# Two-layer gated block with attention on one core: batch and window loops written out, and the 682 gated columns cut as 5 x 114 + 112

### Which function is being tuned?

```python
h = _layernorm(x) * (1 + ca) + sa
x = x + ga * attn(h)          # 16 heads, keys and queries of 1024 rows
h = _layernorm(x) * (1 + cb) + sb
x = x + gb * ffn(h)           # two layers, below
```

```python
HID = int(DIM * 4 * 2 / 3)    # 682
h = h @ w1 + b1               # 256 -> 2 * 682
a, g = jnp.split(h, 2, axis=-1)
h = a * jax.nn.gelu(g, approximate=False)
x = x + h @ w2 + b2           # 682 -> 256
```

### What was edited?

All five programs become straight: `periods` and `windows` are Python loops, every wait has a constant, and the branches and register instructions are gone. The order of the work within a batch and a turn is the same. The 682 columns become five chunks of 114 and one of 112, still six, in w1, w2, their biases, ACT's GELU and DVE's product; the load of w2 and of the biases is cut accordingly.

```diff
-FC = -(-HID // P)
-FR = HID - (FC - 1) * P
+FW = 114
+FC = -(-HID // FW)
+FR = HID - (FC - 1) * FW
...
-            def pair(i, more):
-                with eng.Fori(1, NT - 1) as t:
-                    step(i, t, i * NT + t)
-                step(i, NT - 1, i * NT + (NT - 1))
-                if more:
-                    step(i + 1, 0, i * NT + NT)
-            with eng.Fori(0, PAIRS - 1) as i:
-                pair(i, True)
-            pair(PAIRS - 1, False)
+            for it in range(1, PAIRS * NT):
+                step(it // NT, it % NT, it)
...
-            batch(0, True, False)
-            with eng.Fori(1, B - 1) as b:
-                batch(b, False, False)
-            batch(B - 1, False, True)
+            for b in range(B):
+                batch(b, b == 0, b == B - 1)
...
-                    load_f(w2_sb[:, l, 0:FC - 1], w2[l, 0:(FC - 1) * P].rearrange("(k p) n -> p k n", p=P))
-                    load_f(w2_sb[0:FR, l, FC - 1], w2[l, (FC - 1) * P:HID])
+                    load_f(w2_sb[0:FW, l, 0:FC - 1], w2[l, 0:(FC - 1) * FW].rearrange("(k p) n -> p k n", p=FW))
+                    load_f(w2_sb[0:FR, l, FC - 1], w2[l, (FC - 1) * FW:HID])
...
-                        cc, rows = m % FC, P if m % FC < FC - 1 else FR
-                        col = (HID if m < FC else 0) + cc * P
+                        cc, rows = m % FC, FW if m % FC < FC - 1 else FR
+                        col = (HID if m < FC else 0) + cc * FW
```

More of the change, by code:

```diff
@@ L490, in _ @@
                     load_f(w1_sb[:, l], w1[l].rearrange("(k p) n -> p k n", p=P))
-                    load_f(w2_sb[:, l, 0:FC - 1], w2[l, 0:(FC - 1) * P].rearrange("(k p) n -> p k n", p=P))
-                    load_f(w2_sb[0:FR, l, FC - 1], w2[l, (FC - 1) * P:HID])
+                    load_f(w2_sb[0:FW, l, 0:FC - 1], w2[l, 0:(FC - 1) * FW].rearrange("(k p) n -> p k n", p=FW))
+                    load_f(w2_sb[0:FR, l, FC - 1], w2[l, (FC - 1) * FW:HID])
                     for n in range(2):
                         o = n * HID
-                        load_f(b1_sb[:, l, n, 0:FC - 1], b1[l, o:o + (FC - 1) * P].rearrange("(k p) -> p k", p=P))
-                        load_f(b1_sb[0:FR, l, n, FC - 1:FC], b1[l, o + (FC - 1) * P:o + HID].unsqueeze(1))
+                        load_f(b1_sb[0:FW, l, n, 0:FC - 1], b1[l, o:o + (FC - 1) * FW].rearrange("(k p) -> p k", p=FW))
+                        load_f(b1_sb[0:FR, l, n, FC - 1:FC], b1[l, o + (FC - 1) * FW:o + HID].unsqueeze(1))
                     load_f(b2_sb[:, l], b2[l].partition_broadcast(P))
@@ L546, in window @@
                         store(w, s, *before, it - 1)
-                if is_window(t, NT - 1) and not isinstance(i, int):
+                if is_window(t, NT - 1) and i < PAIRS - 1:
                     for w in S:
@@ L779, in w2_block @@
                 for cc in range(FC):
-                    rows = P if cc < FC - 1 else FR
+                    rows = FW if cc < FC - 1 else FR
                     mm = pe.matmul(psum[:, bk, 0:D], hid[0:rows, cc, :], w2_sb[0:rows, l, cc, :],
@@ L1415, in blk @@
                     for cc in range(FC):
-                        rows, m = (P if cc < FC - 1 else FR), FC + cc
+                        rows, m = (FW if cc < FC - 1 else FR), FC + cc
                         dve.scalar_tensor_tensor(out=gl[0:rows, cc, :],
@@ L1483, in window @@
             def window(i, t, it):
-                ahead = not (is_window(t, NT - 1) and isinstance(i, int))
+                ahead = not (is_window(t, NT - 1) and i == PAIRS - 1)
                 turn(0, t, it)
@@ L1684, in window @@
                 turn(0, t, it)
-                turn(1, t, it, ahead=not (is_window(t, NT - 1) and isinstance(i, int)))
+                turn(1, t, it, ahead=not (is_window(t, NT - 1) and i == PAIRS - 1))
             windows(gp, window)
```

### Where does the old version spend its time?

One profiled execution on the slowest core, in us unless ns is written; L12 is line 12 of the kernel. 1 busy time (PEld: TensorE's weight loads), 2 busy tenths in 40 slices (PEclk: granted clock), 3 DMA queues, 4 the chain that ended last, 5 costly groups with the idle time before them and its releaser, 6 DMA issues.

```text
span 5412.5 us, 93107 instructions
## 1 busy us (share of the span) xinstructions
PE 5115.0 (95%) x29772; PEld 3075.7 (57%) x29772; DVE 4064.5 (75%) x10911; ACT 2800.6 (52%) x5521; POOL 1135.6 (21%) x1469
## 2 busy tenths in 40 slices
PE   4999999999999979999999999999999999999998
PEld 1233333333333327777767777777677777767776
DVE  3887878787787847777777777777777777777776
ACT  1565666666666644454544454444445444444544
POOL 2202111120211002222222222222222222222221
PEclk7999999999999989999999999999999999999999
DMA  4433332332332310000000000000000000000000
GB/s 112 99 58 64 46 65 51 59 63 47 64 57 54 53 34 7 6 11 6 7 27 13 7 6 11 6 25 14 9 7 6 11 6 29 7 11 7 6 9 6
DMA packets 165020, 160.44 MB, mean 30 GB/s; under 512 B 26228, under 2 KB 157128, under 8 KB 164560
## 3 DMA queue, kind: packets, MB, share of 16 engines
q1 hardware_dynamic: 164688, 156.42, 13.6%
HBM read 111.48 MB, written 44.09 MB: 29 GB/s over the span
## 4 chain that ended last, share of the span: by engine, by line
PE 77%; DVE 12%; issue 5%; SPq 2%; DMA 2%; POOL 1%; ACT 0%; DVEq 0%; POOLq 0%; ACTq 0%
PE psum L874 14%; PE psum L806 10%; PE psum L638 8%; PE psum L656 7%; PE psum L668 7%; PE psum L781 7%; PE psum L845 5%; PE psum L854 4%; PE psum L829 4%; PE psum L837 4%; DVE mx L1158 3%; PE psum L818 2%; PE psum L621 2%; DVE big_s L1361 2%; DVE big_s L1376 1%
## 5 line engine op out<-in xcount | busy, mean ns | idle before, releaser
L1158 DVE TENSOR_REDUCE mx<-psum 128x1 f32<-128x512 f32 x2048 | 1334.1, 685 | 342.0 <-PE psum L638 336.4
L943 ACT ACTIVATE pr<-psum 128x1024 f32<-128x1024 f32 x1024 | 1020.7, 1022 | 661.2 <-PE psum L656 648.2
L1004 ACT ACTIVATE big_s<-big_s,mxl_s 128x256 f32<-128x256 f32 x1024 | 507.5, 496 | 635.2 <-DVE mxl_s L1369 635.2
L874 PE MATMUL psum<-hlT_s,w_sb 128*128 128x128 f32 (+1 forms) x6144 | 787.8, 281 | 24.2 <-DVE hlT_s L1406 21.9
L638 PE MATMUL psum<-stack 96*128 96x512 bf16 x2048 | 732.3, 391 | 56.4 <-DVE zt L1142 16.8
L874 PEld LDWEIGHTS psum<-hlT_s,w_sb 128*128 128x128 f32 (+1 forms) x6144 | 693.5, 180 | 158.3 <-ACT hlT_s L1019 55.3
L806 PE MATMUL psum<-wqkv_sb,uT_s 128*128 128x512 f32 x1536 | 748.0, 610 | 1.0 <-DVE uT_s L1322 1.0
L656 PE MATMUL psum<-stack 99*128 99x512 bf16 x2048 | 619.3, 384 | 29.1 <-issue 23.1
L638 PEld LDWEIGHTS psum<-stack 96*128 96x128 bf16 x2048 | 198.0, 97 | 748.0 <-DVE mx L1158 279.4
L668 PE MATMUL psum<-pr,vg 128*32 128x512 f32 x4096 | 550.3, 610 | 0.4 <-ACT pr L943 0.4
L829 PE MATMUL psum<-kT_s,qz_s 128*128 128x256 f32 x2048 | 513.5, 389 | 0.0
(11 more groups left out here) (165 smaller groups left out, 6529.0 us busy)
## 6 DMA issues: line engine op xcount, KB each, us to landing
stack<-parts_d SPq DMA_DIRECT2D x384, 128.0 KB, 5.6
parts_d<-parts SPq DMA_DIRECT2D x64, 384.0 KB, 2.7
hn<-in_x SPq DMA_DIRECT2D x8, 1024.0 KB, 7.4
xr<-in_x SPq DMA_DIRECT2D x8, 1024.0 KB, 5.5
x_d<-xr SPq DMA_DIRECT2D x8, 1024.0 KB, 8.8
tab<-tab_d SPq DMA_DIRECT2D x32, 256.0 KB, 2.6
mask_s<-in_mask SPq DMA_DIRECT2D x64, 128.0 KB, 2.2
out_x<-o_s SPq DMA_DIRECT2D x64, 128.0 KB, 1.7
```

Of the source, the lines that this page charges most:

```text
L874: mm = pe.matmul(psum[0:rows, bk + 1 + m // 4, (m % 4) * P:(m % 4 + 1) * P], w1_sb[:, l, k, col:col + rows], w["hlT"][:, k, :], start=(k = ...
L943: act.activation(pr[:, e % 2, 2 * pair:2 * pair + 2, :], psum[:, 2 * pair:2 * pair + 2, :], ACT.Exp, scale=DH ** -0.5).then_inc(s_exp, 1)
L1004: ins = act.activation(w["big"][:, h, :], w["big"][:, h, :], ACT.Exp, bias=w["mx"][:, h:h + 1], accum_out=w["z"][:, h:h + 1])
L1158: dve.tensor_reduce(mx[:, u % 2, m, kh:kh + 1], psum[:, src, :], AX.X, ALU.max).then_inc(s_max, 1)
```

### How long did it take before?

| what | value |
|---|---|
| median of 3 runs | 5422.86 us (5417.71 to 5425.76) |
| the profiled execution | 5414.4 us, span of the core 5412.5 us |
| busy: PE, PEld | 5115.0 us (95%), 3075.7 us (57%) |
| busy: DVE, ACT, POOL | 4064.5 us (75%), 2800.6 us (52%), 1135.6 us (21%) |
| set-up | 0 to about 150 us |
| attention stage | about 150 to 2005 us, a batch some 235 us |
| window stage | 2005 to 5412.5 us, a window some 104.5 us |
| mean granted TensorE clock | 0.983 of 2.4 GHz |

### What did the forecast say?

PE was taken to bound the kernel, with three quarters of the chain of waits. 33.5 (batch ends) + 12 (window loops) + 74 (chunks) = 120 us off 5414.4 gave 5294, plus 8.5 to the median: 5302 us, range 5240 to 5345.

### Faster or slower?

Run time went down by 2.3%.

The changed kernel takes 5296.61 us (median of 4 runs, 5295.15 to 5300.14), the kernel before in the same session 5423.59 us (5417.71 to 5425.76). The ratio is 0.977, 95% interval 0.975 to 0.979: 127 us less. The forecast was 5302 us, range 5240 to 5345.

A forecast was written before the change was run, and what follows sets the result against it.

The forecast's parts named there:

- Batch-loop ends: Five taken ends of the batch loop, 7.3 us each, go with the branches: 36.5 us less.
- What is late next: Third step of a batch: waits for the 12 stacks DMAs give back 0.6 us an end, 3 us in all.
- Window-loop ends: Last pair's copy saves 7.2 us, the pair loop, taken twice, 2.5 us each: 12 us less (10 to 22).
- Register instructions: They run on sequencers beside the engines and no row shows an engine waiting for one: nothing counted.
- The chunks: Window stage: chunks of 114 and 112 save 2.3 us a window, 74 us over 32 windows (46 to 136).
- the cap by ACT's copies: Products behind Y's w1 need ACT's copies, so 0.4 of the 0.65 us saved in that w1 counts.
- w1 of X in the first layer: DVE is busy until just before it starts L1350, so at most 0.08 us of the saving counts.
- 114 as a full tile: Chunks of 114 and 112 columns run on PE as full tiles, taken from matmuls over 99 rows.
- Pair starts: Waits of a pair's start for its rows of x stay as they are: no change counted.
- (b): Rival: 114 columns are a partial tile as 42 are, tile term about nothing, 5377 us; chance 0.09.
- (c): Rival: straight code must be fetched for every window, 147 us of idle PE, 5449 us; chance 0.07.
- (a): Rival: PE alone bounds, caps by ACT and DVE move along; tile term 136 us, time 5241 us; chance 0.12.

The follow-up runs named there:

- straight program alone: The changed kernel's straight code with column chunks of 128 and 42 in place of 114 and 112: 5363.95 us, ratio 0.990 to the kernel before.
- the loops with 114: The kernel before, its loops kept, with column chunks of 114 and 112: 5347.89 us, ratio 0.987.
- the chunk runs: Column chunks changed: 114 and 112 in the kernel before, 5347.89 us; 122 and 72 in the changed kernel, 5310.31 us; 124 and 62 there, 5379.25 us.

### Why was the prediction right, and which of its steps were not?

**Batch-loop ends: right.** 36.5 us counted, 37.5 in the trace of before when all ten long steps are summed, and all of it went (straight program alone). What the earlier trace rows were read for held.

**What is late next: the mechanism right, the size not.** I took 0.6 us an end, 3 us in all, from 0 to 1.1. The changed kernel's profiled execution gave back 8 us, and 1.6 more in the 19th step; other executions 2 to 6, so that trace is the worst of ten. One row, was too few for a wait that differs so much between executions, and I had taken batch 1 for a bad case, when it was an ordinary one. That the twelve copies are the cause is shown by sending six of them earlier.

**Window-loop ends: right.** 12 us counted, 13.6 found: 6.8 in the last pair's copy and 2.6 + 4.3 for the pair loop, where I had taken 2.5 each without a row. The trace of before had one, the branch at the end of the pair loop, and it would have given 3.8 for each:

```profile
L282 PEldq COMPARE_BRANCH  x3: 79/3840/3901, 2943.7 to 4634.0; - x3
```

**Register instructions: wrong.** I counted nothing, since no row shows an engine waiting for one. A row did: the 0.16 us ahead of L1306 in the earlier trace rows, which the profile puts down to L1304. All instructions of that line, in the kernel before:

```profile
L1306 DVE TENSOR_TENSOR o_s<-o_s,xs x64: 424/426/716, 2110.2 to 5409.5; 128x256 f32<-128x256 f32 x64
L1306 DVEq FUSED_REGOPS  x48: 71/76/82, 2110.1 to 5214.4; - x48
its engine sat idle before it (us, times) until:
  DVE o_s L1304: 7.7, 48
```

48 times, in the loops alone, VectorE's sequencer works out the address of the tile of x, and the engine waits 0.16 us. From L1304's start to L1306's it is 0.57 to 0.59 us; in the changed kernel 0.45 to 0.46. The kernel before holds the comparison within itself: the other 16 of its 64, whose tile has a constant number, have no such row, no such idle, and 0.45 to 0.46 us. In the straight program with 128 columns the whole window is 0.21 us shorter, and 0.20 of that stands in Yp, which waits for VectorE. With the chunks the gain is 0.30 (102.01 to 101.71). No run took the register instructions out alone, so that the whole of it is theirs is argued from these rows. "A further gain, not a loss" was in the text, but not in the sum: 7 to 10 us.

**The chunks: right in kind, 8 us too small.** Between before and the loops with 114 a window loses 2.55 us. Taken apart by the starts of PE's blocks: w2 and the block behind it 4 x 0.37 (counted 0.36); w1 of Y 0.65 less 0.15 in Xp and 0.15 in the products, 2 x 0.35 (counted 0.4: the cap by ACT's copies was read rightly in the earlier trace rows); w1 of X in the second layer 0.42 less what Yt waits for VectorE, 0.09 (counted 0); w1 of X in the first layer 0.26 (counted 0.08). This last was the step that failed, in two places. I took the recorded end of L1306 as the earliest start of L1350, 0.08 us away. But in these traces an instruction of VectorE that waits for nothing else starts 0.07 to 0.08 us ahead of the recorded end of the one before, as the changed kernel shows at this very place:

```profile
2332.16 0.71 DVE L1298 TENSOR_TENSOR o_s<-o_s,xs 128x256 f32<-128x256 f32 x1
2332.80 0.68 DVE L1342 COPY kT_s<-psum 128x512 f32<-128x512 f32 x1
```

So there was room for some 0.16 us. Counted from the start of Y's w2, before and in the loops with 114: L1306 starts at 16.21 and 15.83 (that is w2 and Xwoa), L1350 at 16.89 and 16.34, D2 at 17.90 and 17.27, Xw2 at 19.62 and 18.97. L1350 came 0.17 us closer to L1306, and D2 another 0.08 closer to L1350: D2 was not bound by VectorE alone, as I had it; which of its two inputs it waited for, Xw1b or GELU behind Xw1a, is open.

**114 as a full tile: right.** 72 is full and 62 is not. The weight loads follow their columns, 174 to 178 ns for 112 and 114 against 192 for 128; so the loads show no step that would speak against 114. The rule of the Trainium skill (TensorE: Matmul & The Clock Gate, Weight-path perf modes) that the prediction weighed keeps to other types than float32, and no run here shows it at work.

**Not counted at all: batch 0.** The diff changes the partitions of the loads of w2 and of the biases, and I priced only what PE does with them. They stand in SyncE's program ahead of copies that PE waits for, 4.7 us already before. This was the largest single error, 11 us. That the loads cause it is shown by moving them; that w2's large one runs on fewer engines is read from the packets in flight; how the loss divides between it and the biases is open.

**Pair starts: wrong.** I let them stay as they are. Their loads are issued by SyncE when VectorE is done with the pair before, and land some 8 us later. VectorE came to wait longer for them (18.5 us before, 21.3 now, over the three), and the three windows lost 4.6 us. That the shorter turns are the reason is argued: the loops with 114 lose the same 4.6, the straight program with 128 only 1.3.

So the forecast came near by cancellation: the windows gave 17 us more than counted, the loop ends and the start 4 us more, and batch 0, the stacks and the pair starts took back 23 us more than counted. The range rested on the counted terms alone and held it because the errors had both signs; that is luck in part. The forecast's last 8.5 us, from the profiled execution up to the median, had no counterpart either: the changed kernel's profiled execution lay at its median.

Of the rivals, (b) is refuted by the chunk runs and (c) by the straight program alone. (a), PE alone, asked for 136 us of the chunks and got 82; the caps held except for X's w1 (0.18 us in the first layer, 0.09 in the second, of 2.55).

### To carry to other kernels

Where a diff changes the shape of a tensor's chunks, price its loads too: count the partitions that a DMA covers, and look at what stands behind the load in the issuing engine's program. Where a stall is removed, list every transfer that had the stall as its cover, and take its wait from several places of the trace, since it varies from one execution to the next. And an idle of a tenth of a microsecond that the profile puts down to the engine's own instruction before may be the address that its sequencer works out in a loop.

### What did the runs show of the chip that I had not expected?

w2's load ran at 385 GB/s over 128 partitions, 137 over 114, 67 over 124 and 46 over 122. The count of partitions matters by its divisors: 112 keeps as many engines busy as 128 (306 GB/s in its stretch) and is as good for the issues behind it (2.99 us for three, 3.17 with 128).

The wait of 13.6 us in batch 0 cost more than itself. PE had been idle since 169.6 us, the granted clock is 0.50 (1.2 of 2.4 GHz) from the middle of the wait to behind its end, and the step behind the wait took 4.83 us instead of 3.74:

```profile
176.00:180.00 4.00, 0.00 (x0) 0.00 (x0) 0.00 (x0) 0.00 (x0) 0.00 (x0) 0.50 0.76 211
184.00:188.00 4.00, 4.00 (x14) 0.76 (x12) 1.98 (x3) 2.05 (x2) 0.00 (x0) 0.50 0.00 0
```

A chunk of 62 or 42 rows among full ones costs the same 0.28 + 0.11 us in w2: the price is that of changing over and back, not of what the chunk lacks.
